# Attention and channel-mixing block on one core: an inverse square root of seven operations and a new order of tasks in the 56 later iterations

### What does this kernel compute?

```python
def _layernorm(x, eps=1e-05):
    return (x - mean(x)) / sqrt(var(x) + eps)

def attention(x):                     # x: (8, 1024, 256)
    q, k, v = x @ Wq[h], x @ Wk[h], x @ Wv[h]           # per head, D = 64
    scores = q @ k.T / sqrt(64) + rel_table[clip(s - t + 16, 0, 32), h]
    w = softmax(where(s <= t, scores, -inf))
    return concat_heads(w @ v) @ Wp + bp

def mix(x):
    x_prev = x shifted by one token within its batch, zero first
    xr, xk = mu_r * x + (1 - mu_r) * x_prev, mu_k * x + (1 - mu_k) * x_prev
    return sigmoid(xr @ W_r.T) * (square(relu(xk @ W_k.T)) @ W_v.T)

x = x + _layernorm(attention(_layernorm(x)))
x = x + _layernorm(mix(_layernorm(x)))
```

### Which lines change?

The inverse square root keeps its seed by integer arithmetic on the bits, with other constants, and then takes five operations where there were six, so seven in all where there were eight. In `body` the tasks of SyncE, TensorE, ScalarE, VectorE and GpSimd come in a new order; the tasks themselves, their tiles and their buffers stay, and so do the banks. TensorE takes the feed-forward value matmuls (`ffn`) after `q0` and turns the maxima ahead of `v0`. VectorE begins with a maximum. The first eight iterations (`early`) keep their order but for the dropped step. In the diff below these are left out: the order of SyncE's transfers, the second half of ScalarE's list (`key_high`, `head_parts`), and the second half of VectorE's, where the steps of `z`, `xh` and `y` are spread anew between the same tasks.

```diff
--- before.py
+++ after.py
@@ -35,7 +35,9 @@
 
 RSQRT_SEED = float(0x5F3759DF) - 0.5 * (2.0 ** 31 + 2.0 ** 23)
 NEWTON = 3
-LN_OPS = 2 + 2 * NEWTON
+ROOT_SCALE, ROOT_SEED = -0.5298169851303101, 519898352.0
+ROOT_FIRST, ROOT_MIDDLE, ROOT_LAST = 1.590299129486084, 1.98297119140625, 1.7694787979125977
+LN_OPS = 7
 
 ALU = mybir.AluOpType
 ACT = mybir.ActivationFunctionType
@@ -55,7 +57,7 @@
                ("k1", 0, "qkv")]
 
 
-TASKS = [("o2", 1, "prev"), ("o3", 0, "prev"), ("ffn", 1, "ffn"), ("q0", 0, "qkv"), ("o0", 1, "att"),
+TASKS = [("o2", 1, "prev"), ("o3", 0, "prev"), ("q0", 0, "qkv"), ("ffn", 1, "ffn"), ("o0", 1, "att"),
          ("o1", 0, "att"), ("v0", 1, "qkv"), ("q1", 0, "qkv"), ("k0", 1, "qkv"), ("k1", 0, "qkv"),
          ("v1", 1, "qkv"), ("x2t", 0, "mix"), ("proj", 1, "proj"), ("rk", 0, "mix")]
...
@@ -984,16 +986,16 @@
                     score(m, par, 0, 1, at)
                 if has["prev"]:
                     weigh_values(3, m, par, 1)
+                if has["att"]:
+                    score(m, par, 0, 2, at)
+                if has["next"]:
+                    fill(m, par, 1, at)
+                if has["att"]:
+                    score(m, par, 0, 3, at)
+                if has["qkv"]:
+                    project_qk("q0", n, pair * P, ring)
                 if has["ffn"]:
                     tail_value(n)
-                if has["att"]:
-                    score(m, par, 0, 2, at)
-                if has["next"]:
-                    fill(m, par, 1, at)
-                if has["att"]:
-                    score(m, par, 0, 3, at)
-                if has["qkv"]:
-                    project_qk("q0", n, pair * P, ring)
                 if has["next"]:
                     fill(m, par, 2, at)
                 if has["att"]:
@@ -1004,11 +1006,10 @@
                 if has["att"]:
                     weigh_values(0, m, par, 0)
                     weigh_values(1, m, par, 0)
+                if has["next"]:
+                    transpose_maxima(0, n)
                 if has["qkv"]:
                     project_v("v0", n, 4 * par, pair // 2 * 2 * P, ring)
-                if has["next"]:
-                    transpose_maxima(0, n)
-                if has["qkv"]:
                     project_qk("q1", n, pair * P, ring)
                 if has["next"]:
                     fill(m, par, 4, at)
...
@@ -1415,33 +1416,29 @@
                     high_outputs(1, m, par, 1)
                 if has["att"]:
                     exponential(m, par, 0, 3)
+                if has["qkv"]:
+                    high_part("q0", m, par, at)
+                if has["att"]:
                     high_probs(m, par, 0, 3)
-                if has["qkv"]:
-                    high_part("q0", m, par, at)
-                if has["att"]:
                     exponential(m, par, 0, 4)
                     high_probs(m, par, 0, 4)
                     exponential(m, par, 0, 5)
                     high_probs(m, par, 0, 5)
+                if has["next"]:
+                    shift(m, par, 1, 0)
                 if has["qkv"]:
                     values_high("v0", m, par)
-                if has["next"]:
-                    shift(m, par, 1, 0)
+                    high_part("q1", m, par, at)
                 if has["att"]:
                     high_outputs(0, m, par, 0)
-                if has["qkv"]:
-                    high_part("q1", m, par, at)
-                if has["att"]:
                     exponential(m, par, 0, 6)
                     high_probs(m, par, 0, 6)
                     exponential(m, par, 0, 7)
                 if has["qkv"]:
                     high_part("k0", m, par, at)
+                    high_part("k1", m, par, at)
                 if has["att"]:
                     high_probs(m, par, 0, 7)
-                if has["qkv"]:
-                    high_part("k1", m, par, at)
-                if has["att"]:
                     exponential(m, par, 0, 8)
                 if has["qkv"]:
                     values_high("v1", m, par)
...
@@ -1575,17 +1573,20 @@
                     dve.wait_ge(root, LN_OPS * k + step)
                 plain(dve)
                 if step == 0:
-                    dve.tensor_scalar(half_var[:], mv[:, 1:2], eps, -0.5, ALU.add, ALU.mult).then_inc(root, 1)
+                    dve.tensor_scalar(half_var[:], mv[:, 1:2], eps, ROOT_SCALE, ALU.add, ALU.mult).then_inc(root, 1)
                 elif step == 1:
-                    dve.tensor_scalar(r[:, 0:1].bitcast(I32), half_var[:].bitcast(I32), -0.5, RSQRT_SEED, ALU.mult,
+                    dve.tensor_scalar(r[:, 0:1].bitcast(I32), half_var[:].bitcast(I32), -0.5, ROOT_SEED, ALU.mult,
                                       ALU.add).then_inc(root, 1)
-                elif step % 2 == 0:
-                    at = step // 2 - 1
-                    dve.tensor_scalar(a[:], r[:, at:at + 1], r[:, at:at + 1], half_var[:], ALU.mult,
-                                      ALU.mult).then_inc(root, 1)
+                elif step == 2:
+                    dve.tensor_scalar(a[:], r[:, 0:1], r[:, 0:1], half_var[:], ALU.mult, ALU.mult).then_inc(root, 1)
+                elif step == 3:
+                    dve.tensor_scalar(r[:, 1:2], a[:], ROOT_FIRST, r[:, 0:1], ALU.add, ALU.mult).then_inc(root, 1)
+                elif step == 4:
+                    dve.tensor_scalar(a[:], r[:, 1:2], r[:, 1:2], half_var[:], ALU.mult, ALU.mult).then_inc(root, 1)
+                elif step == 5:
+                    dve.tensor_scalar(r[:, 2:3], a[:], ROOT_MIDDLE, a[:], ALU.add, ALU.mult).then_inc(root, 1)
                 else:
-                    at = step // 2
-                    dve.tensor_scalar(r[:, at:at + 1], a[:], 1.5, r[:, at - 1:at], ALU.add, ALU.mult).then_inc(root, 1)
+                    dve.tensor_scalar(r[:, 3:4], r[:, 2:3], ROOT_LAST, r[:, 1:2], ALU.add, ALU.mult).then_inc(root, 1)
 
             def roots(name, k):
...
@@ -2075,14 +2072,13 @@
 
             def body(n):
                 m, par, at, has = n // 2, n % 2, n % NPAIR, parts_of(n)
+                if has["next"]:
+                    maxima(m, par, 1, 0)
+                if has["att"]:
+                    add_bias(m, par, 0, 1, at)
+                    low_probs(m, par, 0, 0)
                 if has["prev"]:
                     outputs(2, m, par, 1)
-                if has["att"]:
-                    add_bias(m, par, 0, 1, at)
-                    low_probs(m, par, 0, 0)
-                if has["next"]:
-                    maxima(m, par, 1, 0)
-                if has["prev"]:
                     outputs(3, m, par, 1)
                 if has["att"]:
                     add_bias(m, par, 0, 2, at)
@@ -2092,71 +2088,67 @@
                     add_bias(m, par, 0, 3, at)
                 if has["mix"]:
                     statistics("x2", x2[(par + 1) % 2][:], n - MIX_LAG, x2_ready, n - MIX_LAG + 1)
-                if has["next"]:
-                    maxima(m, par, 1, 2)
                 if has["ffn"]:
                     gated(n)
+                if has["next"]:
+                    maxima(m, par, 1, 2)
+                if has["qkv"]:
+                    low_part("q0", m, par, at)
+                if has["next"]:
+                    maxima(m, par, 1, 3)
+                if has["att"]:
+                    outputs(0, m, par, 0)
                 if has["mix"]:
                     root_step("x2", n - MIX_LAG, 0)
-                if has["qkv"]:
-                    low_part("q0", m, par, at)
-                if has["mix"]:
                     root_step("x2", n - MIX_LAG, 1)
-                if has["att"]:
-                    outputs(0, m, par, 0)
-                if has["next"]:
-                    maxima(m, par, 1, 3)
                 if has["att"]:
                     outputs(1, m, par, 0)
                 if has["mix"]:
                     root_step("x2", n - MIX_LAG, 2)
                     root_step("x2", n - MIX_LAG, 3)
+                if has["xt"]:
+                    statistics("xh", xh[:], n + LEAD, xh_in, 16 * (n + LEAD + 1))
+                if has["mix"]:
                     root_step("x2", n - MIX_LAG, 4)
-                if has["ffn"]:
-                    statistics("z", z, n - FFN_LAG, z_ready, n - FFN_LAG + 1)
-                if has["qkv"]:
-                    values_low("v0", m, par)
+                if has["xt"]:
+                    root_step("xh", n + LEAD, 0)
                 if has["mix"]:
                     root_step("x2", n - MIX_LAG, 5)
-                if has["next"]:
-                    maxima(m, par, 1, 4)
-                if has["mix"]:
-                    root_step("x2", n - MIX_LAG, 6)
-                if has["qkv"]:
-                    low_part("q1", m, par, at)
-                if has["att"]:
-                    add_bias(m, par, 0, 7, at)
-                if has["ffn"]:
-                    root_step("z", n - FFN_LAG, 0)
-                if has["mix"]:
-                    root_step("x2", n - MIX_LAG, 7)
```

(130 more changed lines are left out.)

14 lines of the change are left out of this document (removed).

### What did one profiled run look like?

The page is one execution under the profiler, slowest core; times in us unless marked ns, Lnnn a source line. Parts: engine busy times, 40 slices in busy tenths (PEclk is TensorE's granted clock), DMA queues, the critical chain, the costliest instruction groups (busy, mean ns, idle before and its releaser), DMA issues. The chain is left out here.

```text
span 2156.4 us, 76507 instructions
## 1 busy us (share of the span) xinstructions
PE 2060.5 (96%) x29913; PEld 1385.0 (64%) x29913; DVE 1923.5 (89%) x5232; ACT 1766.0 (82%) x2663; POOL 1797.3 (83%) x1491
## 2 busy tenths in 40 slices
PE   5899999999999999999999999999999999999976
PEld 2456666666666666676676666666666667667655
DVE  7888889999999999999999999999999999888857
ACT  4799888888888888888888888888888888888744
POOL 3678778988898898888898898888889898888862
PEclk9999999999999999999999999999999999999988
DMA  7111223323223322222332322332322332222251
GB/s 182 41 51 51 51 58 76 73 54 72 67 64 75 80 57 65 63 70 69 81 66 59 68 73 64 75 80 50 73 64 66 73 78 49 58 54 68 59 130 39
DMA packets 337656, 148.01 MB, mean 69 GB/s; under 512 B 173072, under 2 KB 336528, under 8 KB 337296
## 3 DMA queue, kind: packets, MB, share of 16 engines
q1 hardware_dynamic: 337296, 143.11, 27.6%
HBM read 25.04 MB, written 43.06 MB: 32 GB/s over the span
## 5 line engine op out<-in xcount | busy, mean ns | idle before, releaser
L2330 POOL TENSOR_TENSOR probs<-probs_f,probs 128x1024 f16<-128x1024 f32 (+3 forms) x704 | 1115.8, 1600 | 162.3 <-ACT probs L1207 160.7
L1187 ACT ACTIVATE probs_f<-score_ps,score_unit 128x1024 f32<-128x1024 f32 (+3 forms) x704 | 620.2, 881 | 252.4 <-DVE score_ps L1661 121.0
L1643 DVE TENSOR_REDUCE row_max<-max_ps 128x2 f32<-128x1024 f32 (+1 forms) x634 | 623.8, 1001 | 2.1 <-PE max_ps L777 1.3
L1207 ACT CAST probs<-probs_f 128x1024 f16<-128x1024 f32 (+3 forms) x704 | 572.2, 814 | 17.6
L811 PE MATMUL misc<-v_pair,probs 128*128 128x65 f16 x4608 | 439.1, 194 | 0.3 <-DVE y L1827 0.3
L812 PE MATMUL misc<-v_pair,probs 128*128 128x64 f16 x4608 | 437.9, 193 | 0.0
L813 PE MATMUL misc<-v_pair,probs 128*128 128x65 f16 x4608 | 437.0, 193 | 0.0
L811 PEld LDWEIGHTS misc<-v_pair,probs 128*128 128x128 f16 x4608 | 415.9, 97 | 32.7 <-issue 26.9
L812 PEld LDWEIGHTS misc<-v_pair,probs 128*128 128x128 f16 x4608 | 417.8, 97 | 0.6
L813 PEld LDWEIGHTS misc<-v_pair,probs 128*128 128x128 f16 x4608 | 417.9, 97 | 0.0
L675 PE MATMUL misc<-xT,w_split 128*128 128x512 f16 x1512 | 361.7, 381 | 0.5 <-DVE v_calc L1616 0.4
(11 more groups left out here) (240 smaller groups left out, 3787.6 us busy)
## 6 DMA issues: line engine op xcount, KB each, us to landing
v_pair<-v_calc SPq DMA_DIRECT2D x64, 516.0 KB, 3.9
o_scratch<-o_stage SPq DMA_DIRECT2D x128, 256.0 KB, 3.5
xh<-x SPq DMA_DIRECT2D x56, 128.0 KB, 3.0
x_res<-x SPq DMA_DIRECT2D x56, 128.0 KB, 3.0
out<-tail SPq DMA_DIRECT2D x56, 128.0 KB, 1.7
shift_all<-shift_row SPq DMA_DIRECT2D x256, 1.0 KB
probs<-wqkv SPq DMA_DIRECT2D x3, 1024.0 KB, 7.5
probs<-band_scratch SPq DMA_DIRECT2D x8, 144.0 KB, 4.3
```

The source lines that it names most:

```text
L1187: nc.scalar.activation(dst, score_ps[t % 2][:, :, 0:width], ACT.Exp, scale=score_unit[:]).then_inc(exp_done, 1)
L1207: nc.scalar.copy(dst, src).then_inc(hi_done, 1)
L1643: last = dve.tensor_reduce(dst[:, :, i % 4:i % 4 + 1], tile[:, :, col:col + width], AX.X, ALU.max)
L2330: pool.tensor_tensor(low, copy_of(par + ahead, t)[:, 0:2 * width], high, ALU.subtract).then_inc(lo_done_pool, 1)
```

### What were the times without the change?

| what | value |
|---|---|
| time, median of 3 runs | 2159.37 us (2158.67 to 2161.04) |
| the profiled execution: time, span | 2158.2 us, 2156.4 us |
| TensorE busy | 2060.5 us (96%) |
| VectorE busy | 1923.5 us (89%) |
| ScalarE busy | 1766.0 us (82%) |
| GpSimd busy | 1797.3 us (83%) |
| mean granted clock of TensorE | 0.989 of full speed |

### Did it help?

Run time stayed within half a per cent, down by 0.37%.

| kernel | time, median | runs |
|---|---|---|
| before | 2158.89 us (2158.37 to 2161.04) | 5 |
| after | 2150.59 us (2149.66 to 2152.85) | 5 |

The ratio is 0.9963, 95% interval 0.9951 to 0.9975: 8.3 us, or 0.37%, faster. The profiled execution took 2152.8 us, with a span of 2150.9 us, and so lies 2.2 us above the median.

The account below looks back on a forecast made before the run. TensorE was taken to set the pace in the 56 later iterations. From 2159.4 us, some 9.5 us of its waits for maxima and 0.5 us at the start and end were taken off: 2149.4, say 2150 us, range 2131 to 2165.

Parts of the forecast that it names:

- TensorE sets the pace, the shown idle is 0.8%: In the 56 later iterations TensorE bounds; its shown idle is 2.42 and 4.07 us in two stretches of 400 us.
- The gain is two thirds of the shown idle, alike in all 56 iterations: Over the 56 later iterations, some 9.5 us removed, two thirds of 14.5 us of TensorE's shown idle.
- a sixth of the 57 us: Weight loads for the maxima's matmuls wait 57 us for VectorE in 56 iterations; some 9.5 us real and removed.
- The small term beside it: First eight iterations and the end, where two roots get a step shorter: 0.5 us more gain.
- VectorE is off the bound, so its time counts only where it shortens a wait of TensorE: VectorE, 93% busy, loses 269 ns four times an iteration, 60 us in 56; gains only by shortening TensorE's waits.
- GpSimd's wait for x2's root goes, and the time with it: GpSimd's 48.5 us wait in 50 iterations should mostly go; it reaches TensorE only through freed score tiles.
- ScalarE's wait for GpSimd: Some of ScalarE's 76.2 us of waiting for GpSimd should go with GpSimd's wait for the root of x2.
- The rival: TensorE waits once an iteration for a bank, 0.2 us each, 56 times: 2171 us; slower by over 0.2%, chance 0.17.

### Why was the prediction right in its time and wrong in its way?

The forecast was 2150 us, faster; measured were 2150.6 us. The sum that led there does not stand, so that the two agree to within a microsecond is luck.

**The main cause.** The shorter root alone, in the old order of all tasks, took 2153.1 us against 2157.9 us: 4.9 us of the 8.3 us. VectorE's total load is not the main part of it: with an idle product in the place of each dropped step VectorE was as busy as before, and the kernel still took 2154.6 us against 2158.8 us. The rest, about 3 us, goes with the new order of tasks, but is not clear of the noise: the intervals of the ratios to before overlap (0.9951 to 0.9975 for the whole change, 0.9967 to 0.9986 for the root alone). In the traces it shows in one iteration, the last but one, which has no projections of q, k and v left: 32.3 us before, 31.0 us with the root alone, 28.1 us after. The four kernels with all engines in the new order took 28.1 to 29.0 us for it, the old root included; three with the shorter root in the old order took 30.9 to 31.0 us, and one with the old root and a single step moved 30.6 us, so the 1.3 us between before and the root alone cannot be put down to the root.

**More than half of what that iteration gained is clock.** TensorE's granted clock fell to half in it for 6.8 us before and for 3.4 us with the root alone, and the 24 matmuls of the output projection took 5.09 and 4.44 us; after the change the clock stayed at full speed and they took 2.79 us, 2.3 of the 4.2 us. In each of the four kernels with all engines in the new order it stayed up through this iteration, in each of the seven others it fell. Ahead of it TensorE had a wait of 2.08 us before, 2.04 us with the root alone and 1.27 us after. No run changes that wait alone, so what keeps the clock up is not shown beyond this.

**"TensorE sets the pace, the shown idle is 0.8%" held for the full iterations.** The 52 of them took 31.9 us on average before, with a shortest of 31.7 us. In the late one without projections it did not hold: TensorE was busy 27.2 of 32.3 us.

**"The gain is two thirds of the shown idle, alike in all 56 iterations" failed in its place and its source.** In 52 iterations the change gained 4.2 us, not some 9; as much again came in the single late iteration, which the prediction priced like the others. The term itself, a sixth of the 57 us that weight loads wait for VectorE's maxima, is not where time was found: with the root alone, 4.9 us faster, those waits were 28.4 and 21.2 us in 50 iterations, against 29.6 and 21.2 us. What went were waits for the low part of the key, for the shift row, at the last score tile, and around the matmuls of v1, the second projection of v. The small term beside it, 0.5 us for the first eight iterations and the end, doesn't show either: the first stretch scatters from 349.4 to 355.4 us over ten traces, and the end took 114.2 us in both.

**"VectorE is off the bound, so its time counts only where it shortens a wait of TensorE" held, but the place was wrong.** A dropped step is also less than its record: the records summed to 60 us, as forecast, but overlap, and VectorE's busy time fell by 29.8 us with the root alone, 0.13 us a step. In the old order four idle products of 264 to 274 ns in the dropped steps' places changed the gain from 4.9 to 4.2 us; one step moved ahead of a low part and a bias, with no work added, cost 8.4 us. In the new order the four idle products turned a gain of 8.3 us into a loss of 20 us, and one of them, at y, cost about 2 us. The new order with the old root was 21 us slower than before. So the new order has spent the time that the shorter root freed. The prediction priced the two parts as if they added up.

**"GpSimd's wait for x2's root goes, and the time with it" failed as a cause.** The wait did go: 48.5 us in 50 iterations to no row. But the root alone took it away too, down to 2.5 us, and with x2's value held back until an idle product had run it came back to 47.8 us, while the kernel, with idle products in the place of all four dropped steps, took 2153.9 us against 2157.6 us. GpSimd is 89% busy from 400 to 2000 us and has slack; its wait for ScalarE grew instead, from 101.1 us to 164.3 us. ScalarE's wait for GpSimd, which was to fall too, stayed at 75 us.

**What of the root's gain can be followed in the trace.** In the kernel before, GpSimd waited for z's root 10.9 us, in 23 of 50 iterations, and not at all in the three kernels with the shorter root in the old order. Behind that wait stand the final normalisation and then the low part of the key, for which TensorE's feed-forward value matmuls wait. GpSimd in an iteration with a late z:

```profile
1437.67 1.22 POOL L400 TENSOR_SCALAR tail<-tail,z_mv,z_r 128x256 f32<-128x256 f32 x1 [0.50 <-DVE z_r L1588]
1438.98 0.73 POOL L2377 TENSOR_TENSOR tail<-x,tail 128x256 f32<-128x256 f32 x1
1439.79 0.67 POOL L2345 TENSOR_TENSOR x_parts<-xh,x_parts 128x256 f16<-128x256 f32 x1
1440.41 0.68 POOL L2371 TENSOR_TENSOR key_parts<-tail,key_parts 128x256 f16<-128x256 f32 x1
```

and TensorE right behind it:

```profile
1441.15 0.83 PE L859 MATMUL misc<-ffn_split,key_parts 128*128 128x256 f16 x6 [0.20 <-POOL key_parts L2371]
```

In that iteration the matmuls ahead lasted 3.08 us up to this start, against 2.73 us in most. So it was in seven iterations in a row, in which GpSimd waited 0.3 to 0.5 us for z; its waits of 0.85 us and more near the end cost TensorE nothing there. What these matmuls took above the shortest of their kind fell from 2.4 to 0.9 us in 52 iterations with the root alone. That is 1.5 of some 4 us. The rest of the root's gain is made of small waits, and which step's shortening takes each away stays open; no run holds back the value of z, xh or y. In the old order the seventh step of x2's root stands ahead of the low part and the bias that proved sensitive, and it is now of the kind that takes 208 ns and not 269 ns; that may be part of it, and was not tried by itself.

**What the new order gains and gives back in full iterations.** It took away waits for the shift row, 4.3 us in 52 iterations before, 4.5 us with the root alone, under 0.3 us after. SyncE used to issue a transposing transfer right ahead of the shift row, the small transfer that a score tile needs: for 1.7 to 2.4 us in nine of the 12 iterations with such a wait, for 1.2 us in the other three. The Trainium skill, page "DMA: Bandwidth & Descriptors", section "Issuing engines are not separate DMA queues", says of the time that a sequencer takes to start a DMA that it is "usually small relative to the DMA itself". Here the trace does not agree: of a median of 2.7 us from issue to landing the issue took 1.2 us, and where it took 2.10 us the matmuls waited 0.86 us for the transfer issued after it. Against that the shortest iteration rose by 0.1 us, mostly where the third score tile now follows the value matmuls directly (2.73 to 2.81 us for them): the two cancel, and both the root alone and the whole change took 1656.2 us for these 52 iterations.

**The rival did not come, but something near it did with the old root.** It said that TensorE would wait once an iteration for a bank that VectorE empties late, because of what VectorE now does first, and 2171 us. With the old root the new order had a wait of that kind for a score tile and not for a bank: the third one waited for the first tile's low part 49 times, 13.6 us in all from 400 to 2000 us, and the time was 2179.4 us.

### What carries over to other kernels?

Price a change of a task list and a change of a task's length together: here a list that is 21 us slower with the old root is a gain when each of four roots has one step less. A long total wait of an engine off the bound (48.5 us) is no promise; hold the awaited value back and see whether the time moves. Look at the iterations that lack a part of the work as well as at the full ones: here TensorE waited more in one of them, and its clock fell, which cost 2.3 us. And look at what stands ahead of a small, urgent transfer in its queue.

### What was not expected of the hardware?

- The issue of one transposing transfer of 128 rows of 512 float16 held SyncE's queue for 1.2 to 2.4 us in the kernel before (median 1.24 us of 56), where the medians of the plain ones were 0.33 to 0.68 us. Why it took twice its median in some iterations stays open.
- A 128x1 step that needs the one right before it starts 0.32 to 0.38 us after it (y's chain, 991.27, 991.65, 991.97 us in the whole change); with a step of another root between, starts are 0.12 to 0.20 us apart. So a dropped step is worth some 0.1 to 0.4 us by its neighbours (an estimate from these starts), not its 0.27 us.
- In the iteration in which TensorE was held up most (27.2 us busy of 32.3) its granted clock went from 2.4 to 1.2 GHz for 6.8 us. It fell during a wait of 2.08 us, 22.3 us into the iteration, of which TensorE had been busy 17.9 us. In the same iteration after the change it had been busy 18.7 us of the first 22.3, with a wait of 1.27 us in that place, and the clock stayed at 2.4 GHz.
